# Edge tiles' segment sums added to stored rows by an adding scatter, and destinations projected into queries alone

### What does this kernel compute?

```python
h = maximum(layernorm(x), 0)
q = h @ Wq + bq;  k = h @ Wk + bk;  v = h @ Wv + bv;  e = edge_attr @ We
k_j = k[src] + e;  v_j = v[src] + e;  q_i = q[dst]
alpha = sum(q_i * k_j, per head) / sqrt(C)
alpha = softmax of alpha over the edges that share a dst
out = segment_sum(v_j * alpha, dst) + h @ Ws + bs
return x + out
```

### What does the change do?

`project_dst` multiplies the dst rows by Wq alone (256 columns instead of 512, bias `bias2[:, 0:D]`). `skip_and_x` and the semaphores `s_qs` and `s_part` go. `add_sums` writes `ps_sums + (bv - bk)` to `final`, with `bias_vk` a 128 x 256 tile loaded by broadcast and subtracted once; the part bs + bv - bk is no longer in a bias row. All scatters to `out` get `compute_op=ALU.add`, so a row of sums is added to the row of y that lies in HBM. The gather waits on `s_eT` of the tile that held its ring slot. The table of the late scatter gets two more DVE instructions, which mask the rows already added. The bias set-up has two broadcast loads of 128 rows in place of one row load, and shorter rows.

```diff
-        bias2 = sb("bias2", [P, 4 * D], F32R)
+        bias2 = sb("bias2", [P, 3 * D], F32R)
+        bias_vk = sb("bias_vk", [P, D])
...
+        ps_q = ps_q_bank[:, 0:D]
...
             def gather(n):
                 r = n % ER
-                wait(pool, s_part, n + 1 - ER)
+                wait(pool, s_eT, n + 1 - ER)
...
                     in_=final[:, m, :], in_offset=None,
-                    bounds_check=N - 1, oob_is_err=False).then_inc(s_scattered, 16)
+                    bounds_check=N - 1, oob_is_err=False, compute_op=ALU.add).then_inc(s_scattered, 16)
...
-                in_=fixed, in_offset=None, bounds_check=N - 1, oob_is_err=False).then_inc(s_fix_out, 16)
+                in_=fixed, in_offset=None, bounds_check=N - 1, oob_is_err=False, compute_op=ALU.add).then_inc(s_fix_out, 16)
...
-            for k, given in enumerate((bq, bv, bk)):
+            for k, given in enumerate((bq, bk, bs)):
                 act.dma_start(bias_row[:, k * D:(k + 1) * D], given.rearrange("(a b) -> a b", a=1))\
                     .then_inc(s_bias_in, 16)
-            act.dma_start(bs_row[:, :], bs.rearrange("(a b) -> a b", a=1)).then_inc(s_bias_in, 16)
+            act.dma_start(bias_vk[:, :], bv[:].partition_broadcast(P)).then_inc(s_bias_in, 16)
+            act.dma_start(bias_k_all, bk[:].partition_broadcast(P)).then_inc(s_bias_in, 16)
...
-            act.dma_start(bias2[1:2, 0:2 * D].bitcast(F32), bias_low.bitcast(F32)).then_inc(s_bias2, 16)
-            act.dma_start(bias2[1:2, 2 * D:3 * D].bitcast(F32), bias_low_k.bitcast(F32)).then_inc(s_bias2, 16)
-            act.dma_start(bias2[1:2, 3 * D:4 * D].bitcast(F32), bias_low_s.bitcast(F32)).then_inc(s_bias2, 16)
+            act.dma_start(bias2[1:2, :].bitcast(F32), bias_low.bitcast(F32)).then_inc(s_bias2, 16)
...
+                dve.scalar_tensor_tensor(out=span_skip[:, :], in0=dst_col[:, 1:TILES + 1], scalar=1 / APART,
+                                         in1=limit[:, :], op0=ALU.mult, op1=ALU.is_lt).then_inc(s_over, 1)
+                dve.wait_ge(s_over, 2)
+                dve.wait_ge(s_cols, 4)
+                dve.scalar_tensor_tensor(out=scatter_rows[:, :], in0=span_skip[:, :], scalar=float(SKIP),
+                                         in1=scatter_rows[:, :], op0=ALU.mult, op1=ALU.add).then_inc(s_over, 1)
...
-            def skip_and_x(n):
-                dve.wait_ge(s_qs, n + 1)
-                dve.tensor_tensor(final[:, n, :], ps_qs[:, D:2 * D], x_edge[n % ER][:, 1, :], ALU.add)\
-                    .then_inc(s_part, 1)
...
-                dve.tensor_tensor(final[:, m, :], final[:, m, :], ps_sums, ALU.add).then_inc(s_final, 1)
+                dve.tensor_tensor(final[:, m, :], ps_sums, bias_vk[:, :], ALU.add).then_inc(s_final, 1)
...
-                skip_and_x(n)
...
-            dve.tensor_tensor(bias_low, bias_row[:, 0:2 * D], bias_high[:, 0:2 * D].bitcast(F32), ALU.subtract)
-            dve.tensor_tensor(bias_low_s, bs_row[:, :], bias_high[:, 3 * D:4 * D].bitcast(F32), ALU.subtract)
-            dve.tensor_tensor(bias_low_k, bias_row[:, 2 * D:3 * D], bias_high[:, 2 * D:3 * D].bitcast(F32),
-                              ALU.subtract).then_inc(s_bias_cut, 1)
+            dve.tensor_tensor(bias_low, bias_row[:, :], bias_high.bitcast(F32), ALU.subtract).then_inc(s_bias_cut, 1)
+            dve.tensor_tensor(bias_vk[:, :], bias_vk[:, :], bias_k_all, ALU.subtract).then_inc(s_bias_vk, 1)
...
-            def product(to, which, w, low_ready=None):
+            def product(to, which, w, n, low_ready=None):
...
-                        pe.matmul(to, high[:, c, :], w[part][:, c, :], start=c == 0 and part == 0,
+                        pe.matmul(to, high[:, c, :], w[part][:, c, 0:n], start=c == 0 and part == 0,
...
-                product(ps_qs[:, :], 1, w_qs, lambda: pe.wait_ge(s_hT_low, n + 1))
-                pe.matmul(ps_qs[:, :], ones2[:, :], bias2[:, 0:2 * D], start=False, stop=True)\
-                    .then_inc(s_qs, 1)
+                product(ps_q, 1, w_qs, D, lambda: pe.wait_ge(s_hT_low, n + 1))
+                pe.matmul(ps_q, ones2[:, :], bias2[:, 0:D], start=False, stop=True)
```

More of the change, by code:

```diff
@@ L197, in build @@
         ps_sums_bank = bank("ps_sums")
-        ps_qs = bank("ps_qs")
+        ps_q_bank = bank("ps_q")
         ps_kv = bank("ps_kv")
@@ L209, in build @@
         ps_falls = ps_kv[0:1, 0:TILES]
-        ps_tab = ps_qs
+        ps_tab = ps_q_bank
+        ps_q = ps_q_bank[:, 0:D]
         given_qs = x_in[AHEAD][:, :, :].rearrange("p j d -> p (j d)").rearrange("p (c n) -> p c n", c=KC)
@@ L216, in build @@
         SPLITS = ((w_qs, given_qs), (w_kv, given_kv), (w_e, given_e))
-        spare_row = v_ring[0:1, 0:JT, :].rearrange("p j d -> p (j d)")
-        bias_row = spare_row[:, 0:3 * D]
-        bs_row = spare_row[:, 3 * D:4 * D]
+        bias_row = v_ring[0:1, 0:3, :].rearrange("p j d -> p (j d)")
         bias_high = bias2[0:1, :]
-        bias_low = v_ring[0:1, 4:6, :].rearrange("p a d -> p (a d)").bitcast(F32R)
-        bias_low_k = weighted[0:1, :].bitcast(F32R)
-        bias_low_s = qk[0:1, :].bitcast(F32R)
+        bias_low = v_ring[0:1, 3:6, :].rearrange("p a d -> p (a d)").bitcast(F32R)
+        bias_k_all = qk[:, :]
         limit = final[:, TILES - 2, 0:TILES]
@@ L257, in build @@
         s_bias2 = sem("bias2_ready")
+        s_bias_vk = sem("bias_v_less_k_ready")
         s_w_diff = sem("weights_v_less_k_ready")
@@ L297, in build @@
         s_hT_low_nodes = sem2("hT_low_pair_ready")
-        s_qs = sem("query_and_skip_projected")
         s_src = sem("source_projected")
@@ L305, in build @@
         s_v = sem("v_ready")
-        s_part = sem("final_part_ready")
         s_alpha = sem("alpha_ready")
@@ L580, in _ @@
                             in_=staged(k), in_offset=None,
-                            bounds_check=N - 1, oob_is_err=False).then_inc(s_scat[k], 16)
+                            bounds_check=N - 1, oob_is_err=False, compute_op=ALU.add).then_inc(s_scat[k], 16)
                 for k in range(SLOTS):
@@ L683, in _ @@
             act.wait_ge(s_bias_zero, 2)
-            act.wait_ge(s_bias_cut, 5)
-            act.dma_start(bias2[1:2, 0:2 * D].bitcast(F32), bias_low.bitcast(F32)).then_inc(s_bias2, 16)
-            act.dma_start(bias2[1:2, 2 * D:3 * D].bitcast(F32), bias_low_k.bitcast(F32)).then_inc(s_bias2, 16)
-            act.dma_start(bias2[1:2, 3 * D:4 * D].bitcast(F32), bias_low_s.bitcast(F32)).then_inc(s_bias2, 16)
+            act.wait_ge(s_bias_cut, 3)
+            act.dma_start(bias2[1:2, :].bitcast(F32), bias_low.bitcast(F32)).then_inc(s_bias2, 16)
             act.wait_ge(s_w_low, 3)
@@ L901, in query_key @@
                 dve.wait_ge(s_k, n + 1)
-                dve.tensor_tensor(qk[:, :], ps_qs[:, 0:D], k_sb[:, :], ALU.mult).then_inc(s_qk, 1)
+                dve.tensor_tensor(qk[:, :], ps_q, k_sb[:, :], ALU.mult).then_inc(s_qk, 1)
             def scores(n):
@@ L988, in step @@
                     add_sums(behind)
-            dve.wait_ge(s_bias_in, 64)
-            dve.tensor_tensor(bias_row[:, D:2 * D], bias_row[:, D:2 * D], bs_row[:, :], ALU.add)\
-                .then_inc(s_bias_cut, 1)
+            dve.wait_ge(s_bias_in, 80)
+            dve.tensor_copy(bias_high, bias_row[:, :]).then_inc(s_bias_cut, 1)
             dve.wait_ge(s_bias_cut, 2)
-            dve.tensor_tensor(bias_row[:, D:2 * D], bias_row[:, D:2 * D], bias_row[:, 2 * D:3 * D],
-                              ALU.subtract).then_inc(s_bias_cut, 1)
-            dve.wait_ge(s_bias_cut, 3)
-            dve.tensor_copy(bias_high, spare_row[:, :]).then_inc(s_bias_cut, 1)
-            dve.wait_ge(s_bias_cut, 4)
-            dve.tensor_tensor(bias_low, bias_row[:, 0:2 * D], bias_high[:, 0:2 * D].bitcast(F32), ALU.subtract)
-            dve.tensor_tensor(bias_low_s, bs_row[:, :], bias_high[:, 3 * D:4 * D].bitcast(F32), ALU.subtract)
-            dve.tensor_tensor(bias_low_k, bias_row[:, 2 * D:3 * D], bias_high[:, 2 * D:3 * D].bitcast(F32),
-                              ALU.subtract).then_inc(s_bias_cut, 1)
+            dve.tensor_tensor(bias_low, bias_row[:, :], bias_high.bitcast(F32), ALU.subtract).then_inc(s_bias_cut, 1)
+            dve.tensor_tensor(bias_vk[:, :], bias_vk[:, :], bias_k_all, ALU.subtract).then_inc(s_bias_vk, 1)
             dve.wait_ge(s_weights, 16 * 5 * KC)
@@ L1143, in node_products @@
                                   start=False, stop=False)
-                    done = pe.matmul(at, ones2[:, 0:p], bias2[:, 3 * D:4 * D], start=False, stop=True)
+                    done = pe.matmul(at, ones2[:, 0:p], bias2[:, 2 * D:3 * D], start=False, stop=True)
                 done.then_inc(s_mm[pair], 1)
-            def product(to, which, w, low_ready=None):
+            def product(to, which, w, n, low_ready=None):
                 high, low = (part[:, which, :, :] for part in hT_edge)
@@ L1156, in product @@
                 for c in range(KC):
```

(15 more changed lines are left out.)

### What did one profiled run look like?

How to read it: one execution, slowest core, us unless ns; L and a number is a source line. 1 busy time by engine, 2 the same in 40 slices (tenths; PEclk the granted TensorE clock), 3 DMA queues, 4 the chain that set the end, 5 groups by cost and what they waited for, 6 DMA issues and landing times.

```text
span 985.5 us, 17562 instructions
## 1 busy us (share of the span) xinstructions
PE 913.7 (93%) x6307; PEld 828.7 (84%) x6307; DVE 838.1 (85%) x1936; ACT 552.0 (56%) x1166; POOL 542.7 (55%) x508
## 2 busy tenths in 40 slices
PE   0499999999999999999999999999999999999941
PEld 0499999899899999999999999999999999999810
DVE  3598888989989899898898998989989989899741
ACT  1366656656566566565665655655656656666400
POOL 2654555665565565565565565566555656555131
PEclk9999999999999999999999999999999999999955
DMA  4355445455555555555555555655555655555221
GB/s 143 95 176 171 152 154 184 163 165 186 165 177 180 169 172 187 179 168 185 181 175 173 190 172 170 183 182 170 188 171 169 194 172 172 189 180 167 73 81 18
DMA packets 66997, 161.09 MB, mean 163 GB/s; under 512 B 13982, under 2 KB 29558, under 8 KB 66910
## 3 DMA queue, kind: packets, MB, share of 16 engines
q1 hardware_dynamic: 46502, 109.77, 33.5%
q0 software_dynamic: 18864, 48.88, 17.5%
q10 hardware_dynamic: 1544, 1.32, 0.4%
HBM read 98.04 MB, written 64.31 MB: 165 GB/s over the span
## 4 chain that ended last, share of the span: by engine, by line
PE 92%; DVE 2%; DMA 2%; issue 1%; POOL 1%; ACT 1%; SPq 0%; DVEq 0%; POOLq 0%; ACTq 0%
PE ps_y L1137 19%; PE ps_y L1142 9%; PE ps_qs L1152 9%; PE ps_kv L1152 9%; PE ps_hT L1125 9%; PE ps_sums L1184 5%; PE ps_qs L1157 5%; PE ps_y L1144 5%; PE ps_kv L1175 5%; PE ps_kv L1157 5%; PE ps_hT_edge L1097 4%; PE ps_kv L1178 2%; PE ps_qs L1162 2%; PE ps_e L1115 2%; PE ps_kv L1167 1%
## 5 line engine op out<-in xcount | busy, mean ns | idle before, releaser
L502 POOL TENSOR_TENSOR rstd<-var_eps,minus_half 128x6 f32<-128x6 f32 x98 | 133.3, 1360 | 261.6 <-DVE var_eps L865 261.6
L510 POOL DMA_INDIRECT x_edge<-in_x,tile_rows x196 | 202.1, 1031 | 76.7 <-issue 59.9
L627 ACT ACTIVATE normed<-x_in,shift,rstd 128x256 f32<-128x256 f32 x391 | 221.2, 591 | 0.0
L1137 PE MATMUL ps_y<-w_qs_high,hT_high 128*128 128x256 f32 (+1 forms) x782 | 218.5, 302 | 0.0
L1137 PE MATMUL ps_y<-w_qs_low,hT_high 128*128 128x256 f32 (+1 forms) x782 | 202.3, 281 | 0.0
L843 DVE TENSOR_TENSOR hT_low<-ps_hT,hT_high 128x512 fp32r<-128x512 f32 x196 | 134.2, 685 | 41.0 <-ACT hT_high L647 40.3
L880 DVE TENSOR_TENSOR x_in<-ps_y,x_in 128x512 f32<-128x512 f32 x196 | 134.4, 686 | 34.1 <-PE ps_y L1144 33.4
L1142 PE MATMUL ps_y<-w_qs_high,hT_low 128*128 128x256 f32 (+1 forms) x782 | 155.9, 281 | 0.0
L1137 PEld LDWEIGHTS ps_y<-w_qs_high,hT_high 128*128 128x128 f32 (+1 forms) x782 | 147.8, 189 | 0.0
L1137 PEld LDWEIGHTS ps_y<-w_qs_low,hT_high 128*128 128x128 f32 (+1 forms) x782 | 147.7, 189 | 0.0
L523 POOL DMA_INDIRECT out_rows<-final,tile_rows x98 | 102.6, 1047 | 53.5 <-issue 19.1
(11 more groups left out here) (152 smaller groups left out, 1928.4 us busy)
## 6 DMA issues: line engine op xcount, KB each, us to landing
x_in<-in_x SPq DMA_DIRECT2D x97, 512.0 KB, 6.2
out_rows<-x_in SPq DMA_DIRECT2D x97, 512.0 KB, 3.2
dst_row<-dst_table SPq DMA_DIRECT2D x98, 64.0 KB, 5.5
x_edge<-in_x,tile_rows POOLq DMA_INDIRECT x196, 3.3
e_in<-in_edge_attr,tile_rows POOLq DMA_INDIRECT x98, 6.2
out_rows<-final,tile_rows POOLq DMA_INDIRECT x98, 2.5
final<-dst_table SPq DMA_DIRECT2D x7, 56.0 KB
x_in<-in_x SPq DMA_DIRECT2D x1, 336.0 KB, 6.4
```

The source lines that it names most:

```text
L502: pool.tensor_tensor(rstd[n % AHEAD][:, :], var_eps[:, :], minus_half[:, :], ALU.pow)\
L510: pool.indirect_dma_start(out=to, out_offset=None, in_=table[:, :], in_offset=bass.IndirectOffsetOnAxis(ap=tile_rows[:, n, k:k + 1], axis= ...
L627: done = act.activation(normed[0:p, j, :], x_in[n % XR][0:p, j, :], ACT.Relu, scale=rstd[r][0:p, 2 + j:3 + j], bias=shift[r][0:p, 2 + j:3 ...
L1137: pe.matmul(at, hT[pair][:, k, c, 0:p], w_qs[part][:, c, D:2 * D], start=c == 0 and part == 0, stop=False)
```

### How fast was the old version?

| | |
|---|---|
| median of 3 runs | 987.05 us (986.74 to 988.0) |
| the profiled execution, own time | 987.26 us |
| its span, first to last instruction | 985.5 us |
| mean granted TensorE clock | 0.977 |
| PE, PEld busy | 913.7 us (93%), 828.7 us (84%) |
| DVE busy | 838.1 us (85%) |
| ACT, POOL busy | 552.0 us (56%), 542.7 us (55%) |
| DMA | 161.09 MB, mean 163 GB/s |

### What was predicted before the run?

The prediction took PE's instruction stream to price the 98 steps. 79.4 us saved less 16.4, 1.7, 4.2 and 4 lost gave 53 us, so 987.3 became 934 us, range 912 to 962.

### Faster or slower?

New time over old: 0.9399, so faster.

The changed kernel takes 927.80 us (median of 4 runs, 927.44 to 928.79); the kernel before took 987.22 beside it (4 runs, 986.74 to 988.0). The ratio is 0.9399 [0.9383, 0.9415], a gain of 59 us. The profiled execution, the longest of the four (928.79), has a span of 927.0 against 985.5.

What follows compares the result with a forecast made beforehand.

Steps and rivals of the forecast that it cites:

- the likeliest case: The forecast with its own bounds, 918 to 950 us, point 934; chance 0.62.
- PE, 79.4 us: PE in all 98 steps: seven matmuls go from 512 to 256 columns, saving 0.81 us a step if unhindered.
- Rival 4: PE's weight loads set the pace, so no gain: 987 us; chance 0.03, shared with a coincidence of gain and loss.
- The wait behind `sums_of`, 16.4: Step behind `sums_of`: PE waits for `hT_edge_low`, giving back 1.26 us in each of 13 groups.
- the step after, 1.7: Step following that wait: DVE starts late, another 0.13 us allowed per group, 1.7 us given back.
- Plain steps, 4.2: PE's second `node_transposes` against DVE's L843: 0.05 us lost in about 84 steps, bounds 0 and 13.
- First four steps, 4: DVE makes tables there and can stop PE: 1 us lost in each, 4 us, bounds 1 and 6.
- Adding scatter: POOL and queue 0: gathers come 0 to 2.2 us later, 1.1 taken; costs nothing, covered by 1.1 to 2.1 us.
- Rivals 2 and 3: Adding scatter delays gathers: rival 2 still faster, 950 to 985 us, chance 0.17; rival 3 slower, 0.06.
- Start and end at nothing: Bias set-up costed at nothing, bounds -2 to +1 us; at the end `fixed` may cost up to 2.2, taken as 0.
- DVE's share over 88%: Sign named for the forecast: DVE's busy share of the span rises over 88%, from 85% before.
- Rival 1: `sums_of` wait only half as long, plain steps do not wait: 908 (no loss) to 918 us; chance 0.12.

Runs made afterwards that it cites:

- the version with the shares spread: Changed kernel with the reciprocal and product of `sums_of` moved into the next step, PE's and ACT's share-turning parts moved later too: 915.32 us, 0.9273.

### Why was the prediction right, and where it was not?

934 was forecast and 927.8 came, inside the range; the likeliest case held. The mechanism held too: columns buy PE time, and the step behind `sums_of` gives part of it back. Several terms were mis-sized, and that their sum came within 6 us is in part luck: misses on both sides cancelled.

- **PE, 79.4 us.** Held: 8.30 a step, 0.12 a matmul. Undoing the columns alone takes back everything. Rival 4 fell. The loads are busy for 85% of the span after and 84% before, and PE still lost 74 us of busy time. The Trainium skill (Perfetto Trace Analysis, Identifying the Most-Contended Engine) judges TensorE's headroom by the busy share of the loads, beside the floating-point rate reached; by the loads this trace disagrees for 512 to 256 columns, as loads at 84% left a gain of 6%. From 256 to 128 there is next to none.
- **The wait behind `sums_of`, 16.4, and the step after, 1.7.** Their sum, 18.1, was near: 15.5 measured. Its pieces were wrong, and the sum is near by luck. The share-turning step loses 0.92 (9.62 - 8.28 less the 0.42 of the turning itself, 9.53 - 9.11 in the earlier trace rows), not 1.26; the step after loses nothing (8.28), not 0.13; and 0.27 goes lost a step earlier. There ACT's `expd` and `ends_of` stand ahead of the normalising (527.57 and 527.76 above) and PE's second `node_transposes` starts 3.78 us into the step (530.69 after 526.91) against 3.56 in a plain one (548.67 after 545.11). The working followed the path through ACT to PE's second `node_transposes` for the plain step alone. As PE is late by 0.27 itself, 1.26 becomes 0.99, and 0.92 was found. That this 0.27 is ACT's is read from the trace; no run moved them.
- **Plain steps, 4.2.** Nothing: 8.28 to 8.31. The value taken had been drawn from an even race of 0.15 us either way; it was decided in favour of PE, even with the DVE operation put back: in a plain step of the kernel after DVE's L849 ends at 548.45 and PE's second `node_transposes` starts at 548.67.
- **First four steps, 4.** 2.4 over the first eight, 1.8 of it in the third and fourth: 9.13 and 9.10 after, 9.00 and 9.04 before. They gained nothing at all, near the 1 us each that was forecast, but two steps lost it and not four. The table is in the chain of the kernel after alone.
- **Adding scatter.** Forecast 1.1 us more on issue and transfer. Measured: issue 1.64 against 1.05, and queue 0's time is longer than in the run with the plain scatter by 25.3% x 16 x 927.0 less 19.8% x 16 x 927.3, that is 815 us, over 98 scatters and 16 engines 0.52. Together 1.11: the middle of a wide bound, 0 to 2.2, hit by luck. It is covered, as the run with the plain scatter shows. Rivals 2 and 3 fell; with one more scatter (1.3 us of POOL) the cover is just used up, so the margin of 1.1 to 2.1 us was of the right size.
- **Start and end at nothing.** The start was missed: +1.8, where the bound was +1; the first product comes at 40.6 to 40.9 in all kernels with this start, against 39.11. At the end, 0.55 is the bare issue of `fixed` (1.53 against 0.98, inside the bound given). The rest of the +1.0 isn't shown to be a cost of the change: SP's piece of the chain at L475 takes 1.72 instead of 0.94 in this execution, but in the run with 512 columns, which has the same end, it takes 0.94 and the end is 0.9 shorter than before.
- **DVE's share over 88%.** It is 86%. The busy time forecast, 838.1 less 98 x 0.40, over 934, gives 85.5%; the 88% didn't follow from the working.

By its own terms: 79.4 - 15.5 - 2.4 - 1.8 - 1.0 = 58.7, beside 58.5 between the two profiled executions. The 5.6 us by which the forecast's 53.1 was short are plain steps (4.2), groups (2.6) and first steps (1.6), less start and end (2.8).

Rival 1, waits absorbed, was half a truth: the plain steps don't wait, as it has it, but behind `sums_of` 0.92 of the 1.26 is lost and not half. Not this kernel, but the version with the shares spread reaches 915.

### What carries over to other kernels?

Before crediting a faster bottleneck engine with its full saving, list for each kind of step the path that its next operand takes through the other engines, every instruction on it, the rare ones too; the saving ends where that path is longer than the new step. When one engine's rare work overflows one step, moving it inside the step mostly moves the wait (5.8 us won here), while moving a part of it into the neighbouring step removes it (12.5). An operation that stands just ahead of a wait costs little to keep and gains little when removed (2.4 us here for 98 times 0.40). An issue that nothing covers, as that of `fixed` at the end, costs its whole length. A difference at the start or end of two profiled executions is worth comparing with further runs before it is put down to the change.

### What did the runs show of the hardware?

- An adding indirect scatter of 128 rows of 1 KB held POOL for 1.64 us against 1.05 for a plain one, landed after 3.8 us against 2.5, and made 96 more packets each in queue 0 ((28352 - 18944) / 98, against the run with the plain scatter). Of the gathers behind it in the same queue `x_edge` landed later, after 5.3 us instead of 3.8, and `e_in` sooner, after 5.7 instead of 6.2.
- Behind equal weight loads, matmuls stood 0.23 us apart at 512 columns, and 0.11 at 256 as at 128, in order of time, at a granted clock of 1.00 (2.4 GHz).
- The first indirect gather's issue took 1.27 us in one kernel and 2.90 in another with the same gathers, and the first four 5.8 and 6.8 us together; no run shows why.
